# Graph network with attention and message passing: preparing and sorting as one program, four gather steps issued during decoding, a node stage in pieces, and a PSUM operand in messages

**Trace summary.** How to read it: one execution, slowest core, us unless ns; L and a number is a source line. 1 busy time by engine, 2 the same in 40 slices (tenths; PEclk the granted TensorE clock), 3 DMA queues, 4 the chain that set the end, 5 groups by cost and what they waited for, 6 DMA issues and landing times. The chain is left out here.

```text
span 7606.3 us, 71089 instructions
## 1 busy us (share of the span) xinstructions
PE 3570.6 (47%) x16583; PEld 3314.3 (44%) x16583; DVE 4721.4 (62%) x7539; ACT 733.2 (10%) x1147; POOL 4711.1 (62%) x4809
## 2 busy tenths in 40 slices
PE   2001114476776767677677776767411112222224
PEld 1001114466666767676676666767311111111112
DVE  8999993567676776767667676777433333333443
ACT  4001100000000000000000000000111111111111
POOL 0000007777777777777777777773277777777774
PEclk9995555555555555555555555555655555555555
DMA  2000004344443444444444443442122221111111
GB/s 35 0 0 0 0 20 103 103 120 118 116 118 103 135 115 120 118 113 121 111 127 115 117 122 100 135 112 83 44 51 53 51 51 50 50 50 50 49 47 29
DMA packets 631893, 600.13 MB, mean 79 GB/s; under 512 B 382418, under 2 KB 385618, under 8 KB 631206
## 3 DMA queue, kind: packets, MB, share of 16 engines
q10 hardware_dynamic: 177888, 320.64, 12.9%
q0 software_dynamic: 153344, 157.33, 10.4%
q1 hardware_dynamic: 300230, 117.47, 5.9%
HBM read 480.76 MB, written 114.19 MB: 78 GB/s over the span
## 5 line engine op out<-in xcount | busy, mean ns | idle before, releaser
L815 POOL DMA_INDIRECT rows<-gr_table,row_of x3224 | 3109.2, 964 | 1946.2 <-issue 1945.0
L1308 POOL DMA_INDIRECT message<-h_table,src_sb x1568 | 1582.8, 1009 | 552.7 <-issue 477.6
L846 PE MATMUL bank<-terms,hot_sum 128*128 128x68 f32 x6448 | 1468.3, 423 | 777.8 <-DVE acc L981 774.2
L846 PEld LDWEIGHTS bank<-terms,hot_sum 128*128 128x128 f32 x6448 | 1409.4, 331 | 826.2 <-DVE hot_sum L1002 820.1
L836 PE MATMUL bank<-gl_step,hot_t 128*128 128x64 f32 x6448 | 1459.1, 421 | 282.4 <-DVE hot_t L970 240.6
L836 PEld LDWEIGHTS bank<-gl_step,hot_t 128*128 128x128 f32 x6448 | 1421.6, 333 | 293.7 <-DVE hot_t L970 290.6
L1329 PE MATMUL bank<-edge_parts,edge_hot 128*128 128x192 bf16 x1568 | 286.3, 364 | 1597.0 <-DVE edge_parts L1391 1597.0
L1022 DVE TENSOR_TENSOR fore<-bank,rows 128x512 f32<-128x512 f32 x403 | 277.7, 689 | 1083.3 <-DMA rows<-gr_table,row_of 1083.3
L1329 PEld LDWEIGHTS bank<-edge_parts,edge_hot 128*128 128x128 bf16 x1568 | 202.6, 140 | 1680.5 <-DVE edge_parts L1391 1669.4
L1384 DVE TENSOR_TENSOR bank<-message,edge 128x512 f32<-128x512 f32 x196 | 142.0, 724 | 1007.1 <-DMA message<-h_table,src_sb 1007.1
L952 ACT ACTIVATE bank<-fore 128x512 f32<-128x512 f32 x403 | 242.4, 602 | 3383.6 <-DVE fore L1022 3383.6
(11 more groups left out here) (264 smaller groups left out, 2867.6 us busy)
## 6 DMA issues: line engine op xcount, KB each, us to landing
place_b<-place_rows ACTq DMA_DIRECT2D x403, 256.0 KB, 3.6
gr_rows<-rows ACTq DMA_DIRECT2D x403, 256.0 KB, 2.0
rows_again<-gr_rows ACTq DMA_DIRECT2D x403, 256.0 KB
rows<-gr_table,row_of POOLq DMA_INDIRECT x3224
gl_step<-gl_table SPq DMA_DIRECT2D x1612, 32.0 KB
edge<-in_edge_attr SPq DMA_DIRECT2D x97, 512.0 KB, 3.6
message<-h_table,src_sb POOLq DMA_INDIRECT x1568, 2.4
pen_s<-pen_rows ACTq DMA_DIRECT2D x52, 64.0 KB, 2.0
```

Source lines behind the costliest of these rows:

```text
L815: pool.indirect_dma_start(rows[k][:, g, :], None, m.gr_table[:, :], bass.IndirectOffsetOnAxis(m.row_of[:, tile:tile + 1], 0)).then_inc(s_g ...
L846: last = pe.matmul(sums_of(r % SUM_SLOTS, g // GROUP_TILES), hot2[r % LAG][:, g, :], by_tile[:, g, :], start=g % GROUP_TILES == 0, stop=g ...
L1308: pool.indirect_dma_start(rows[k][:, e, :], None, m.h2_table[:, :], bass.IndirectOffsetOnAxis(m.src[:, tile:tile + 1], 0)).then_inc(s_gath ...
```

**Timings so far.**

- time, median of 3 runs: 7588.72 us (7580.87 to 7643.47)
- profiled execution: 7608.22 us, its span 7606.3 us
- VectorE (DVE) busy: 4721.4 us (62%)
- GpSimd (POOL) busy: 4711.1 us (62%)
- TensorE (PE) busy: 3570.6 us (47%)
- ScalarE (ACT) busy: 733.2 us (10%)
- counts on VectorE: 46.4 to 143.3 us
- last of prepare on VectorE, first of the sort there: 161.7 us, 170.0 us
- decode: 1095.8 to 1132.4 us
- first gather of attention, first VectorE work of the node stage: 1133.75 us, 5371.09 us
- layer norm of that node stage: 5431.09 to 5450.5 us
- first and last gather of messages: 5461.16 us, 7520.57 us
- gathers of attention: 3224, mean 964 ns, 0.30 us between them
- gathers of messages: 1568, mean 1009 ns, 0.30 us between them
- granted clock of TensorE over the span: 0.547

**Reference program.**

```python
h = jnp.maximum(_layernorm(x, axis=-1), 0.0)
x = x + L0(h, edge_index_t)
h = jnp.maximum(_layernorm(x, axis=-1), 0.0)
x = x + L1(h, edge_attr_64, src, dst)

def L0(node_attr, edge_index):                 # 4 heads of 16
    ngl, ngr = node_attr @ Wl.T, node_attr @ Wr.T
    idx = jnp.concatenate([edge_index, edge_index[:, ::-1]], axis=0)   # 400,000 directed edges
    src, dst = idx[:, 0], idx[:, 1]
    score = (att * leaky_relu(ngl[src] + ngr[dst], 0.2)).sum(-1)
    ex = jnp.exp(score - segment_max(score, src)[src])
    alpha = ex / (segment_sum(ex, src)[src] + 1e-16)
    out = segment_sum(ngr[dst] * alpha[:, :, None], src).reshape(N, 64)
    return gelu(jnp.concatenate([out, node_attr], 1) @ W1.T + b1) @ W2.T + b2

def L1(node_feats, edge_feats, src, dst):
    agg = segment_sum(node_feats[src] + edge_feats, dst)
    h = relu(agg @ W1 + b1) @ W2 + b2
    return batch_norm(h)                       # mean and variance over the nodes
```

**Change tried.** Prepare and sort become one block. All 49 counts go to ScalarE (their discarded output into the accumulator's memory instead of the spare key buffer), and VectorE meanwhile runs stages 1 to 9 of the sort on columns 0 to 3071 and stage 10 on columns 0 to 2047. Once the counts are in and the pads made, VectorE runs stages 1 to 7 on the 256 columns from 3072, stages 8 and 9 on the last 1024, stage 10 on the last 2048, and stage 11 on all. In decode, row_of is made earlier, and GpSimd issues the gathers of the first four attention steps there. In the first node stage GpSimd's presets wait until mixed is written, mixed is written in two pieces, most of the layer norm is done round by round, and its result is written and stored in two pieces. In messages, hot_more compares against node numbers copied to PSUM first, instead of reading them from SBUF.

The diff, cut to its core (Sort is the old sort as a class; its passes are the same):

```diff
+EARLY = 4
...
+        m.rows = [sb(f"rows{k}", [P, STEP_TILES, D], F32, layer0) for k in range(GATHER_SLOTS)]
+        m.s_gath = [sem(f"s_gath{k}") for k in range(GATHER_SLOTS)]
         m.keys = [sb("keys0", [P, ROW], F32, keys_ctx), sb("keys1", [P, ROW], F32, keys_ctx)]
         with ExitStack() as ctx:
-            prepare(m, ctx)
-        if stop == "prepare":
-            return m
-        with ExitStack() as ctx:
-            final = sort(m, ctx)
+            final = prepare(m, ctx, Sort(m, ctx))
...
-    junk, junk_act = (m.keys[1][:, i * ROW // 2:(i + 1) * ROW // 2].bitcast(BF16)[:, 0:2 * EDGE_COLS] for i in range(2))
+    junk = m.acc[:, :, :].rearrange("p b f -> p (b f)").bitcast(BF16)[:, 0:2 * EDGE_COLS]
...
-            for b in range(VECTOR_COUNTS, BLOCKS):
-                at_least(act, s_cnt_act, b - VECTOR_COUNTS)
-                nc.scalar.activation(junk_act, src_f[:, :], ACT.Sign, bias=bias[:, b:b + 1],
+            for b in range(BLOCKS):
+                at_least(act, s_cnt_act, b)
+                nc.scalar.activation(junk[:, :], src_f[:, :], ACT.Sign, bias=bias[:, b:b + 1],
                                      accum_out=below[:, b:b + 1]).then_inc(s_cnt_act, 1)
+            sort.scalar(act)
 
         @block.gpsimd
...
-            for b in range(VECTOR_COUNTS):
-                c.link(dve.tensor_scalar(junk, src_f[:, :], float(P * (b + 1)), None, ALU.is_lt, ALU.add,
-                                         accum_out=below[:, b:b + 1]))
-            dve.wait_ge(s_cnt_act, BLOCKS - VECTOR_COUNTS)
-            c.link(dve.tensor_scalar(below[:, VECTOR_COUNTS:], below[:, VECTOR_COUNTS:], -0.5, float(EDGE_COLS), ALU.mult,
-                                     ALU.add))
-            dve.engine_nop().then_inc(s_cnt, 1)
+            sort.vector_front(dve)
...
+            dve.wait_ge(s_cnt_act, BLOCKS)
+            c.link(dve.tensor_scalar(below[:, :], below[:, :], -0.5, float(EDGE_COLS), ALU.mult, ALU.add))
+            dve.engine_nop().then_inc(s_cnt, 1)
...
+            sort.vector_rest(dve)
+    return sort.at
...
+    FRONT = 3072
+    PADS = 256
+    FRONT_STAGES = 10
...
+    def stages(self, dve, first, last, lo, n):
+
+        at = first * (first - 1) // 2 % 2
+        for stage in range(first, last + 1):
+            for i in reversed(range(stage)):
+                self.one_pass_by_runs(dve, 1 << i, at, 1 << stage, lo, n)
+                at = 1 - at
...
+    def vector_front(self, dve):
+        self.c = Chain(dve, self.s_chain)
+        self.stages(dve, 1, self.FRONT_STAGES - 1, 0, self.FRONT)
+        self.stages(dve, self.FRONT_STAGES, self.FRONT_STAGES, 0, ROW // 2)
+
+    def vector_rest(self, dve):
+        m, c, sign, turn, half, banks, split, held = (self.m, self.c, self.sign, self.turn, self.half, self.banks, self.split,
+                                                      [])
+        self.stages(dve, 1, 7, self.FRONT, self.PADS)
+        self.stages(dve, 8, self.FRONT_STAGES - 1, self.FRONT, ROW - self.FRONT)
+        self.stages(dve, self.FRONT_STAGES, self.FRONT_STAGES, ROW // 2, ROW // 2)
+        self.stages(dve, self.FRONT_STAGES + 1, LOG_ROW - 1, 0, ROW)
+        at = (LOG_ROW - 1) * LOG_ROW // 2 % 2
...
+        @block.gpsimd
+        def _(pool):
+            pool.wait_ge(s_row, 1)
+            for q in range(EARLY):
+                for g in range(STEP_TILES):
+                    tile = q * STEP_TILES + g
+                    pool.indirect_dma_start(m.rows[q][:, g, :], None, m.gr_table[:, :],
+                                            bass.IndirectOffsetOnAxis(m.row_of[:, tile:tile + 1], 0)
+                                            ).then_inc(m.s_gath[q], 16)
...
+            dve.wait_ge(s_moved, 8)
+            c.link(dve.tensor_scalar(pad_row[:, :], m.iota_node[:, 0:1], float(BLOCKS * P), None, ALU.add))
+            c.link(dve.tensor_single_scalar(pad_t[:, :], key_t[:, :].bitcast(I32), NODE_MASK, ALU.bitwise_and))
+            dve.tensor_scalar(m.row_of[:, :], pad_t[:, :], pad_row[:, :], None, ALU.min).then_inc(s_row, 1)
...
-            for q in range(STEPS):
+            for q in range(EARLY, STEPS):
...
+            pool.wait_ge(s_mixed, 2)
...
-            store_blocks(sp, m.h2_table, m.h, s_stored)
-            sp.wait_ge(s_stored, 32)
+            sp.dma_start(m.h2_table[0:FRONT * P, :].rearrange("(b p) f -> p b f", p=P), m.h[:, 0:FRONT, :]).then_inc(s_stored, 16)
+            sp.wait_ge(s_h2, 2)
+            full = (BLOCKS - 1) * P
+            sp.dma_start(m.h2_table[FRONT * P:full, :].rearrange("(b p) f -> p b f", p=P), m.h[:, FRONT:BLOCKS - 1, :]
+                         ).then_inc(s_stored, 16)
+            sp.dma_start(m.h2_table[full:N, :], m.h[0:LAST, BLOCKS - 1, :]).then_inc(s_stored, 16)
+            sp.wait_ge(s_stored, 48)
...
+                    pe.wait_ge(s_mixed, 1 if r < 2 else 2)
...
-            dve.tensor_tensor(mixed[:, :, :].rearrange("p b (h f) -> p b h f", f=DH), by_head[:, :, :, 0:DH],
-                              share[:, :].rearrange("p (b h) -> p b h", h=HEADS).unsqueeze(3).to_broadcast(
-                                  [P, BLOCKS, HEADS, DH]), ALU.mult).then_inc(s_mixed, 1)
+            for lo, hi in ((0, 8), (8, BLOCKS)):
+                dve.tensor_tensor(mixed[:, lo:hi, :].rearrange("p b (h f) -> p b h f", f=DH), by_head[:, lo:hi, :, 0:DH],
+                                  share[:, lo * HEADS:hi * HEADS].rearrange("p (b h) -> p b h", h=HEADS).unsqueeze(3
+                                  ).to_broadcast([P, hi - lo, HEADS, DH]), ALU.mult).then_inc(s_mixed, 1)
...
+                x, h, square = (tile[:, b:b + n, :] for tile in (m.x, m.h, mixed))
+                mean, var = (tile[:, b:b + n] for tile in (m.mean, m.var))
+                dve.tensor_tensor(x, x, bank[4 + r % 2][:, 0:n * D].rearrange("p (b f) -> p b f", f=D), ALU.add
                                   ).then_inc(s_add, 1)
-            dve.wait_ge(s_add, len(rounds))
-            layernorm_steps(m, chain, dve, m.x, m.h, mixed, s_var, s_std, 1).then_inc(s_h2, 1)
+                dve.wait_ge(s_add, r + 1)
+                chain.link(nc_reduce(dve, mean, x))
+                chain.link(dve.tensor_scalar(mean, mean, 1.0 / D, None, ALU.mult))
+                chain.link(dve.tensor_tensor(h, x, mean.unsqueeze(2).to_broadcast([P, n, D]), ALU.subtract))
+                chain.link(dve.tensor_tensor(square, h, h, ALU.mult))
+                chain.link(nc_reduce(dve, var, square))
+            dve.tensor_scalar(m.var[:, :], m.var[:, :], 1.0 / D, LN_EPS, ALU.mult, ALU.add).then_inc(s_var, 1)
+            dve.wait_ge(s_std, 1)
+            chain.link(dve.reciprocal(m.rstd[:, :], m.rstd[:, :]))
+            chain.link(dve.tensor_tensor(m.mean[:, :], m.rstd[:, :], m.rstd[:, :], ALU.mult))
+            chain.link(dve.tensor_tensor(m.mean[:, :], m.mean[:, :], m.var[:, :], ALU.mult))
+            chain.link(dve.tensor_scalar(m.mean[:, :], m.mean[:, :], -0.5, 1.5, ALU.mult, ALU.add))
+            chain.link(dve.tensor_tensor(m.rstd[:, :], m.rstd[:, :], m.mean[:, :], ALU.mult))
+            for lo, hi in ((0, FRONT), (FRONT, BLOCKS)):
+                h = m.h[:, lo:hi, :]
+                dve.scalar_tensor_tensor(h, h, 0.0, m.rstd[:, lo:hi].unsqueeze(2).to_broadcast([P, hi - lo, D]), ALU.max,
+                                         ALU.mult).then_inc(s_h2, 1)
 
 
...
+    numbers_ps, past_ps = (bank[3][:, i * P:(i + 1) * P] for i in range(2))
...
-                        hot_of(hot_more[:, :, :, :].rearrange("p a t n -> p (a t) n"), m.nodes[:, bass.ds(past * P, P)],
+                        dve.tensor_copy(past_ps, m.nodes[:, bass.ds(past * P, P)]).then_inc(s_past, 1)
+                        dve.wait_ge(s_past, r + 1)
+                        hot_of(hot_more[:, :, :, :].rearrange("p a t n -> p (a t) n"), past_ps,
```

More of the change, by code:

```diff
@@ L227, in build, with prepare @@
         return m
-def prepare(m, ctx):
+def prepare(m, ctx, sort):
     nc, t, sb, sem, bank = m.nc, m.t, m.sb, m.sem, m.bank
@@ L282, in prepare @@
     rounds = [(b, min(4, BLOCKS - b)) for b in range(0, BLOCKS, 4)]
-    VECTOR_COUNTS = 28
     with nc.Block() as block:
@@ L337, in _ @@
             pool.memset(m.ident[:, :], 0.0).then_inc(s_ident, 1)
+            sort.gpsimd(pool)
             pool.iota(m.iota_row[:, :], [[1, P]], base=0, channel_multiplier=0,
@@ L389, in _ @@
             last.then_inc(s_past_ps, 1)
+            sort.tensor(pe)
         @block.vector
@@ L490, in _ @@
             c.link(dve.tensor_copy(m.blk_i[:, :], m.blk_f[:, :]))
[L493 to L540, removed]
-                c.link(last)
[L543 to L584, removed]
-                at = 1 - at
[L586 to L616, removed]
-                for k in range(2 * banks):
-                    act.wait_ge(s_tr, n * 2 * banks + k + 1)
-                    nc.scalar.copy(m.keys[1 - held[n]][:, 512 * k:512 * (k + 1)], bank[k][:, :]).then_inc(s_moved, 1)
-    return m.sorted_in
@@ new lines, in _, with __init__, parities, gpsimd @@
```

(152 more changed lines are left out.)

**Estimate beforehand.** VectorE sets the pace to the end of the sort, GpSimd's gathers in attention and messages. Terms of -112 (sort and counts), -15 (decode), -21 (node stage) and -70 us (messages) sum to -218 us: 7371 us, range 7335 to 7410 us.

**Outcome.** Change in run time: -2.6%.

The changed kernel took 7404.85 us (median; 7395.40 to 7416.59) against 7585.01 us (7580.87 to 7643.47) for the kernel before: ratio 0.974, 95% interval 0.970 to 0.978, a gain of about 180 us or 2.6%. The forecast was 7371 us with a range of 7335 to 7410 us. The profiled execution took 7416.59 us, its span is 7414.8 us.

The account below looks back on a forecast made before the run.

Parts of the forecast that it names:

- the 28 counts: Prepare and sort: VectorE loses 28 counting passes of 3.42 us, 98 us with their readouts.
- the gap between two programs: Between prepare and sort: VectorE loses the 8.25 us gap.
- The counts fit behind the sort: Sort: ScalarE's 49 counts end near 229 us, VectorE's front stages near 234 us, so counts are hidden, with little to spare.
- The sort in pieces: Sort stages 1 to 11: about 312 us before, about 306 us in the new pieces.
- the 112 us for sort and counts together: Prepare and sort: counts moved off VectorE and the sort in pieces together give -112 us.
- the widths that the forecast named: Sort operations: 1.23 us for 1024 columns, 0.69 us for 512, interpolated to about 0.95 us for 768.
- the way to a slower kernel that the forecast named: Sort: 484 operations instead of 264, each at 1.23 us, would turn its gain into 270 us more, about 7645 us.
- Messages: Messages: hot_more compared from PSUM no longer stretches gathers from 0.94 to 2.79 us; 48 times some 1.45 us, -70 us.
- Early gathers: Decode: row_of is ready some 26 us before the first gather started; collisions and remaining issues leave -15 us.
- The node stage: Node stage: no wait for the iota, earlier transposes, most of 19.5 us of layer norm in idle time: -21 us.

Follow-up runs that it names:

- second comparison: The unchanged changed kernel run again, against the kernel before on another chip: 7381.48 us against 7596.73 us, ratio 0.972 (0.969 to 0.975).
- A later start: Changed kernel, with TensorE waiting in the node stage until x has been loaded: 7389.84 us.
- the old stage with the early start: Changed kernel with the node stage of before, except that GpSimd's presets wait for mixed and mixed is written in two pieces: 7394.11 us.

**Why the prediction was right in its direction and range, and which steps missed.**

The change takes 180 us of 7585 us (ratio 0.974, 0.970 to 0.978), in a second comparison 215 us of 7597 us (0.972, 0.969 to 0.975). Forecast were 218 us less, 7371 us within 7335 to 7410 us; the measured median lies 5 us below the top of that range.

**The main cause: VectorE no longer counts.** The 28 passes in which VectorE counted keys went to ScalarE, which makes them beside the sort. With prepare and sort as one program and all else as before, the kernel took 7484.1 us against 7594.1 us. The forecast had 98 us for the 28 counts and 8.25 us for the gap between two programs; decode begins 106.9 us earlier (106.2 us with this part alone). It arrives at the end (110 us, 94 to 135 us by the interval), since GpSimd's gathers set the pace of attention from a start that moves along (4275.3 us from decode to the node stage before, 4270.2 us with this part alone). The counts fit behind the sort as forecast: ScalarE's last ends at 228 us, the front stages at 235 us.

**The sort in pieces did not get cheaper.** The forecast had the narrower passes at 6 us less, 312 against 306 us; from each start to the next they took 311.0 us before and 310.1 us after, and this is the 5 us by which the 112 us for sort and counts together were too high. An operation took 0.97 us on 768 columns, 0.42 us on 256 and still 0.22 us on 64, and there are 484 operations in place of 264. Nor do 312 and 306 follow from the widths that the forecast named: 264 operations of 1.23 us are 325 us, and the pieces, with 256 and 64 columns put on the straight line through 0.69 us for 512 and 1.23 us for 1024 (0.42 and 0.22 us), come to about 334 us, which is more and not less. VectorE's busy time did rise so, from 325.1 to 335.9 us. It overstates both, as each operation starts a little before the one ahead has ended. That every operation costs as much as a wide one, the way to a slower kernel that the forecast named, is refuted by these widths.

**Messages: right mechanism, too small.** The forecast said that a comparison with two SBUF operands stretches a gather, and that it would stop once one operand is in PSUM; 48 times 1.45 us, 70 us. Between the first two traces messages took 98 us less. With the SBUF operand put back alone, the stretch of messages grew from 1961.4 to 2050.7 us and the kernel to 7504.1 us. Two sizes were off. The mean cost of a collision was 1.60 us in the trace before (76.9 us over 48 comparisons) and 1.73 us with the operand put back (83.1 us): 28 and 39 of the 48 comparisons start just ahead of a gather, which takes 2.8 us in place of 0.94 us; the others start in the course of a gather and hold only the next one, for 0.9 to 1.6 us. And the forecast put at nothing the gathers that are held by the addition of edge attributes to gathered rows, 0.7 us long with two SBUF operands: 26.3 us over 52 gathers before, 5.1 us over 10 in the changed kernel, though the addition itself was not changed. That it meets fewer gathers because the engines now meet in another phase is inferred. 77 and 21 us are the 98 us. The Trainium skill, page "SBUF — State Buffer", section "Who interferes with whom", says that a VectorE instruction with two SBUF inputs contends with a GpSimd instruction that reads SBUF, and that the one issued second waits for the first. The traces agree where the gather comes second: 2.79 us against 0.94 us, and 0.94 us once an operand is in PSUM. Where the comparison comes second they do not: started 0.34 us into a gather of 0.94 us, it took its usual 2.29 us, and only the next gather was held (2.21 us).

**Early gathers: too high.** The forecast gave them 15 us. From the start of decode to the issue of the 33rd gather it was 78.3 us before and is 75.6 us now, 2.7 us less, and by the node stage even that is lost in the spread: from decode to the node stage it was 4268.1 to 4273.2 us in the six profiles with early gathers, and 4275.3 and 4270.2 us in the two without. The forecast started from 26 us and took off 11 us for collisions with decode's operations and for the gathers that were still to be issued, without a sum for either. The first five took 6.35, 4.86, 6.04, 3.45 and 3.95 us, 26 us with the gaps and 20 us more than usual, so that 27 of 32 were still to be issued when VectorE was done, and the end of the block made all engines wait for them. VectorE stood idle for 38.4 us. The collisions were also wider than the forecast's reason for them, operations with two SBUF operands: the fourth gather took 3.45 us beside two tensor_scalar operations that read one tensor each.

**The node stage: the step that failed.** The forecast let the stage shrink by 21 us, by work that starts earlier or moves into idle time, and left TensorE's rounds as the trace before had them, 3.88 us each. In the profile after, it grew by 20.6 us, from 90.1 to 110.6 us, with the granted clock at 0.50 (1.2 GHz) through all 13 rounds in place of 1.00 (2.4 GHz); a round took 7.34 us. The changed node stage does not bring this about. A later execution of the same program had 1.00 there and the stage at 71.9 us, 18.2 us less than before, close to the forecast; the span was 7378.6 us. And the old stage behind the new sort had 0.50 in one execution and took 125.7 us, against 90.1 us in the kernel before and 86.2 us in the otherwise changed kernel, both at 1.00.

The suspicion that TensorE's shorter idle time ahead of the rounds (9.5 us, against 17.0 us before) keeps the clock down was tested three ways. A later start (17.4 us idle) and the old stage (12.3 us) both showed 1.00 and seemed to confirm it; but the old stage with the early start (9.5 us) showed 1.00 too, and so did the unchanged new kernel. What decides between the two levels in an execution stays open.

The forecast missed here in treating the clock of one trace as a property of the stage: the same program differs by 38.7 us between the two levels, nearly all of the 42 us by which this term missed. The Trainium skill, page "TensorE: Matmul & The Clock Gate", section "Part 1: The HAM clock gate (the "warmup" mystery)", says of the lower clock that "activity releases the throttle". The profile after disagrees: TensorE was busy for 86.5 of 88 us (5263 to 5351 us) and had 0.50 to the end.

**The sum.** In the two first traces the terms (counts and sort, early gathers, node stage, messages) miss by +5, +8, +42 and -28 us, 27 us in all (-191.5 us of span against -218). With the clock of the node stage at the same level in both, the spans differ by 227.7 us (7606.3 and 7378.6), the medians of that comparison by 215 us. So the nearness to the forecast of 218 us is in part luck: messages gave more than forecast, and early gathers and the sort gave less.

**What to carry to other kernels.**

Work that only one engine can do next is worth moving another engine's share beside it, if the start of everything behind moves along; here 98 us of counts and a gap of 8 us went, and 110 us arrived (94 to 135 us by the interval). Before GpSimd is given gathers beside VectorE, look at VectorE's operations there: beside comparisons, additions and scalar_tensor_tensor with two SBUF operands the gathers waited, beside tensor_scalar from SBUF to SBUF too, and beside the comparison with one operand in PSUM they did not. How much such a collision costs depends on how the two engines meet: the full 1.85 us for 28 of 48 comparisons in one kernel, for 39 of 48 in another. A stage that is bound by TensorE should be compared at one granted clock, or over several executions, before a change is judged by it.

**What the runs showed of the hardware that was not expected.**

- TensorE's clock can stay at 1.2 GHz through 88 us in which it is busy 98% of the time, in one execution, and be at 2.4 GHz for the same code in another. Of 11 executions of the kernel before in the last comparison, seven took 7591 to 7598 us (mean granted clock 0.545 to 0.548) and four 7629 to 7634 us (0.543 to 0.545); of six of the changed kernel, four took 7376 to 7383 us (0.541 to 0.543) and two 7420 and 7421 us (0.537 and 0.539). That this spread is the clock of the node stage is inferred from profiles on either level; of the changed kernel one execution on each level is profiled (7416.6 us at 0.50, 7380.4 us at 1.00). It is not all of the spread: the four executions of the first comparison took 7395 to 7417 us, between these two groups, and the kernel before took 7608.2 us in a profile with 1.00.
- In the last node stage of the changed kernel the clock came up only in the midst of a busy stretch:

```profile
7332.00:7352.00 20.00, 8.69 (x25) 4.09 (x26) 11.02 (x10) 2.90 (x5) 0.00 (x0) 0.50 0.00 0
7352.00:7372.00 20.00, 20.00 (x46) 5.72 (x44) 4.23 (x6) 6.91 (x16) 0.00 (x0) 0.70 0.00 0
```

- A gather can be held over more than one VectorE operation: the first early gather took 6.35 us, across a scalar_tensor_tensor of 4.42 us and a tensor_scalar of 2.29 us that followed it at once. The fourth took 3.45 us and ended 0.12 us after the second of two tensor_scalars, of 1.84 us each.
- The other way round, VectorE's tensor_scalar on 4 numbers per partition took 2.51 us (0.17 us in the other rounds) while GpSimd cleared memory beside it, and 5.42 us in the later profile; it ended within 0.03 us of the clearing both times:

```profile
5269.61 7.93 POOL L1208 MEMSET agg<- 128x9408 f32 x1
...
5275.05 2.51 DVE L1313 TENSOR_SCALAR mean<-mean 128x4 f32<-128x4 f32 x1
```
